# Attention interleaved with a ternary FFN: a logarithm moved behind two exponentials, and softmax denominators taken from sums of four score groups

**Profiler page.** How to read it: one execution, slowest core, us unless ns; L and a number is a source line. 1 busy time by engine, 2 the same in 40 slices (tenths; PEclk the granted TensorE clock), 3 DMA queues, 4 the chain that set the end, 5 groups by cost and what they waited for, 6 DMA issues and landing times.

```text
span 983.5 us, 32845 instructions; the slowest of 8 cores (977.5 to 983.5 us)
## 1 busy us (share of the span) xinstructions
PE 947.0 (96%) x12724; PEld 388.2 (39%) x12724; DVE 695.9 (71%) x995; ACT 627.1 (64%) x739; POOL 27.4 (3%) x54
## 2 busy tenths in 40 slices
PE   2999989999999999999999999999999999999997
PEld 1443433443333333333333333333333333444443
DVE  3758878996677677767766776767676777742587
ACT  1666776776777777777777777777777776034322
POOL 0000000000000000000000000000000000100400
PEclk9999999999999999999999999999999999999999
DMA  8588787763111111121112110211110111542694
GB/s 204 153 227 263 234 274 205 227 222 102 35 45 27 41 46 45 45 46 35 33 45 45 45 46 24 45 45 46 30 49 24 45 46 44 150 117 77 185 319 161
DMA packets 30710, 100.73 MB, mean 102 GB/s; under 512 B 3680, under 2 KB 3680, under 8 KB 30304
## 3 DMA queue, kind: packets, MB, share of 16 engines
q1 hardware_dynamic: 20800, 75.56, 24.6%
q0 software_dynamic: 5152, 14.68, 7.3%
q10 hardware_dynamic: 4608, 8.39, 2.3%
HBM read 96.52 MB, written 8.39 MB: 107 GB/s over the span
## 4 chain that ended last, share of the span: by engine, by line
PE 91%; DVE 3%; issue 3%; DMA 2%; ACT 1%; DVEq 0%; ACTq 0%; POOLq 0%
PE PS L340 40%; PE PS L336 15%; PE PS L454 14%; PE PS L470 14%; PE PS L488 3%; PE PS L369 3%; PE PS L411 2%; DMA arena<-wvb 2%; ACT arena L558 1%; PE PS L392 1%; DVE arena L620 1%; DMA arena<-xP 0%; DVE arena L718 0%; PE PS L402 0%; DVE arena L720 0%
## 5 line engine op out<-in xcount | busy, mean ns | idle before, releaser
L558 ACT ACTIVATE arena<-PS 128x1024 bf16<-128x1024 f32 x512 | 498.8, 1020 | 211.3 <-PE PS L454 211.0
L340 PE MATMUL PS<-arena 128*32 128x512 bf16 x7552 | 449.8, 380 | 0.0
L340 PEld LDWEIGHTS PS<-arena 128*32 128x32 bf16 x7552 | 203.3, 97 | 204.7 <-issue 1.1
L454 PE MATMUL PS<-arena 64*128 64x512 bf16 x1024 | 160.6, 382 | 6.3 <-ACT arena L558 3.4
L470 PE MATMUL PS<-arena 128*32 128x512 bf16 x2048 | 157.6, 384 | 0.0
L336 PE MATMUL PS<-arena 128*128 128x512 bf16 x672 | 151.3, 379 | 0.0
L711 DVE TENSOR_TENSOR arena<-arena 128x1024 bf16<-128x1024 bf16 x200 | 136.3, 682 | 0.4 <-ACT arena L558 0.4
L665 DVE TENSOR_SCALAR arena<-PS,arena 128x512 bf16<-128x512 f32 x96 | 71.7, 747 | 54.6 <-PE PS L340 54.5
L700 DVE SCALAR_TENSOR_TENSOR arena<-arena 128x1024 bf16<-128x1024 f32 x64 | 82.2, 1284 | 34.4 <-PE PS L336 24.8
L336 PEld LDWEIGHTS PS<-arena 128*128 128x128 bf16 x672 | 65.6, 98 | 79.5 <-issue 0.7
L454 PEld LDWEIGHTS PS<-arena 64*128 64x128 bf16 x1024 | 32.9, 94 | 123.0 <-issue 122.6
(11 more groups left out here) (50 smaller groups left out, 428.9 us busy)
## 6 DMA issues: line engine op xcount, KB each, us to landing
arena<-w1b SPq DMA_DIRECT2D x16, 1024.0 KB, 7.4
arena<-w1b SPq DMA_DIRECT2D x32, 512.0 KB, 4.1
arena<-w2b SPq DMA_DIRECT2D x16, 1024.0 KB, 7.3
arena<-w2b SPq DMA_DIRECT2D x32, 512.0 KB, 3.9
arena<-xP SPq DMA_DIRECT2D x16, 512.0 KB, 4.5
arena<-xT POOLq DMA_DIRECT2D x32, 256.0 KB, 9.2
outT<-arena ACTq DMA_DIRECT2D x32, 256.0 KB, 4.6
arena<-wvb POOLq DMA_DIRECT2D x2, 1024.0 KB, 15.4
```

Source lines behind the costliest of these rows:

```text
L340: mm = e.matmul(out[32 * q:32 * q + 32, :], stationary[:, c * 128 + 32 * q:c * 128 + 32 * q + 32], moving[c], start=(first and c == 0), st ...
L454: mm = e.matmul(bank(b + hh), kb[hp % 2][rows, kc * 128:(kc + 1) * 128], rhs, start=True, stop=True, tile_position=(64 * hh, 0))
L558: e.activation(out=pt[gi % PR][:], in_=PS[:, b:b + 1024], func=AF.Exp, scale=0.125, bias=-4.0).then_inc(a_exp, 1)
```

**Starting point.**

| | before |
|---|---|
| median of 3 runs | 987.73 us |
| the three runs | 1143.85, 987.73, 983.31 us |
| the profiled execution, its own time | 985.05 us |
| its span on the slowest core | 983.5 us |
| spans of the 8 cores | 977.5 to 983.5 us |
| mean granted TensorE clock of the cores | 0.997 to 0.999 |
| TensorE busy | 947.0 us (96%), 12724 matmuls |
| VectorE busy | 695.9 us (71%), 995 instructions |
| ScalarE busy | 627.1 us (64%), 739 instructions |
| chain that ended last | TensorE 91%, VectorE 3%, issue 3%, DMA 2%, ScalarE 1% |

**Reference program.**

```python
def _quantize(W):
    gamma = jnp.mean(jnp.abs(W))
    return jnp.clip(jnp.round(W / (gamma + EPS)), -1.0, 1.0)

xn = _layernorm(x, axis=-1)
# attention
q = (xn @ Wq.T).reshape(B, T, H, hd)     # k, v in the same way
attn = jnp.einsum('bqhd,bkhd->bhqk', q, k) * scale
attn = attn * pmask[None, None, :, :]    # 1 within a palace, sigmoid(w) elsewhere
attn = jax.nn.softmax(attn, axis=-1)
s = jnp.einsum('bhqk,bkhd->bqhd', attn, v).reshape(B, T, D)
# FFN
h = jax.nn.relu(jnp.einsum('bsd,fd->bsf', xn, _quantize(W1)) + b1)
f = jnp.einsum('bsf,df->bsd', h, _quantize(W2)) + b2
x = x + s * silu(f)
```

**Modification.** Three things. On ScalarE the logarithm of a denominator is issued behind both exponentials of its group and no longer between them. From group 56 on, VectorE adds the sums of two neighbouring groups in place, and a denominator step of TensorE reads two such sums, four groups; it is issued five groups after the first of the four. There are six tiles for sums, where there were four. The second weight block is loaded and quantised two groups later than the first.

```diff
-TR = 4
+TR = 6
...
     if THR_EV.get(_g) == 0:
-        STAGE += [("qz", 0), ("qz", 1)]
+        STAGE.append(("qz", 0))
+    if THR_EV.get(_g - 2) == 0:
+        STAGE.append(("qz", 1))
...
-    DEN = [("raw", g) for g in range(8 * NRAW)] + [("sum", g) for g in range(8 * NRAW, NGR, 2)]
+    DEN = [("raw", g) for g in range(8 * NRAW)] + [("sum", g) for g in range(8 * NRAW, NGR, 4)]
     DEN_AT = {}
     for n, (kind, g) in enumerate(DEN):
-        DEN_AT.setdefault(g + 2 if kind == "raw" else g + 3, []).append(n)
+        DEN_AT.setdefault(g + 2 if kind == "raw" else g + 5, []).append(n)
     DEN_OF = {g: n + 1 for n, (kind, g) in enumerate(DEN)}
 
     def den_end(itp):
 
-        return DEN_OF[8 * itp + (7 if itp < NRAW else 6)]
+        return DEN_OF[8 * itp + (7 if itp < NRAW else 4)]
...
-            last = g % 8 == (7 if kind == "raw" else 6)
+            last = g % 8 == (7 if kind == "raw" else 4)
             if first and itp >= 1:
                 e.wait_ge(v_d, itp)
             if kind == "raw":
                 two = [pt[(2 * g) % PR], pt[(2 * g + 1) % PR]]
             else:
-                two = [tt[g % TR], tt[(g + 1) % TR]]
-                e.wait_ge(v_t, t_at(g + 1))
+                two = [tt[g % TR], tt[(g + 2) % TR]]
+                e.wait_ge(v_f, (g - 8 * NRAW) // 2 + 2)
...
         for g in range(NGR):
             exps(2 * g)
+            exps(2 * g + 1)
             if g >= 8 and g % 8 == 2:
                 ln_den(g // 8 - 1)
-            exps(2 * g + 1)
...
         def tile_sum(g):
             e.wait_ge(a_exp, 2 * g + 2)
             if g - TR >= 8 * NRAW:
-                e.wait_ge(p_d, DEN_OF[(g - TR) // 2 * 2])
+                e.wait_ge(p_d, DEN_OF[(g - TR) // 4 * 4])
             e.tensor_tensor(out=tt[g % TR][:], in0=pt[(2 * g) % PR][:], in1=pt[(2 * g + 1) % PR][:],
                             op=ALU.add).then_inc(v_t, 1)
+
+        def four_sum(g):
+            e.wait_ge(v_t, t_at(g + 1))
+            e.tensor_tensor(out=tt[g % TR][:], in0=tt[g % TR][:], in1=tt[(g + 1) % TR][:],
+                            op=ALU.add).then_inc(v_f, 1)
...
             if g >= 8 and g % 8 == 6:
                 attended(g // 8 - 1)
+            if g >= 8 * NRAW + 2 and g % 2 == 0:
+                four_sum(g - 2)
             for i in GAM_AT.get(g, []):
                 absolute_sum(i)
             if THR_EV.get(g) == 0:
                 quantise(0)
+            if THR_EV.get(g - 2) == 0:
                 quantise(1)
```

More of the change, by code:

```diff
@@ L264, in build_nc @@
     v_u, v_n, v_s, v_t = sem("v_u"), sem("v_n"), sem("v_s"), sem("v_t")
-    v_dc, v_d, v_rc = sem("v_dc"), sem("v_d"), sem("v_rc")
+    v_f, v_dc, v_d, v_rc = sem("v_f"), sem("v_dc"), sem("v_d"), sem("v_rc")
     v_gam, v_gs, v_thr, v_lt, v_qz = sem("v_gam"), sem("v_gs"), sem("v_thr"), sem("v_lt"), sem("v_qz")
```

**Outcome.** Change in run time: -1.5%.

| | before | after |
|---|---|---|
| median | 987.73 us | 969.84 us |
| lowest | 983.31 us | 968.83 us |
| ratio, 95% interval | | 0.9845, 0.9826 to 0.9865 |
| the profiled execution, its own time | 985.05 us | 968.92 us |
| its span on the slowest core | 983.5 us | 967.3 us |

Each median is over five executions, in two of which part of the chip ran slower; the ratio leaves those out, so the ratio and not the difference of the medians is the measure. The kernel is 1.55% faster. The median is 0.16 us under the low end of my range; 0.9845 times the 985.5 us that I started from is 970.2 us.

A forecast was written before the change was run, and what follows sets the result against it. TensorE was taken to set the pace in attention, busy 218.63 of 220 us. From 985.5 us, 11 us for steps and 1 us for logarithm and quantising came off, 2 us of waits were added: 975.5 us, range 970 to 985 us.

The forecast's parts named there:

- A step costs about 0.22 us, and 50 of them 11 us: TensorE's denominator steps in attention: groups with a step last 3.03 us, without 2.81 us; dropping 50 steps saves 11 us.
- The logarithm ... I count 1 us for this and the later quantising together: Idle time before score matmuls, 6.3 us, 3.4 us put down to exponentials, mostly early; both changes together save 1 us.
- I count 2 us of new waits in all: TensorE's denominator steps waiting for VectorE's extra sums where a quantising or moving out of numerators comes before: 2 us lost.
- VectorE rises to about 84%: VectorE in attention: 100 more sums of 0.68 us, 68 us in some 580 us, lift it from 72% busy.
- The stated way to a slower kernel: VectorE late throughout, 50 steps each waiting 0.68 us, 34 us against 12 saved: about 1008 us; slower by over 2%: 0.04.

**Why the direction was right and the predicted gain too small.**

**What the gain is made of.** The kernel took 987.73 us before and 969.84 us after, ratio 0.9845. The main cause is the place of the logarithm: moved behind both exponentials alone, in the kernel before, it brings the time from 984.03 to 976.24 us (ratio 0.9924). Without it the other two parts bring nothing: the changed kernel with the logarithm back between the exponentials takes 987.48 us (ratio 1.0025, 1.0011 to 1.0038). With it they bring the rest. Attention, from the first to the last product with V, in us (core 0 is free of the losses in groups 26 and 50 that come and go from core to core):

| kernel | slowest core | against before | core 0 | against before |
|---|---|---|---|---|
| before | 761.05 | | 758.11 | |
| logarithm moved alone | 751.71 | -9.3 | 750.06 | -8.05 |
| logarithm and later quantising | 749.83 | -11.2 | 749.16 | -8.95 |
| logarithm and steps for four groups | 744.68 | -16.4 | 744.68 | -13.43 |
| all three, the change | 743.77 | -17.3 | 743.78 | -14.33 |
| steps and later quantising, no logarithm | 762.62 | +1.6 | 760.65 | +2.54 |

The work behind attention gives about 1.2 us back (983.5 - 833.67 = 149.8 us before, 967.3 - 816.29 = 151.0 us after, from the last product with V): its one denominator step waits 0.76 us for the last addition.

**"A step costs about 0.22 us, and 50 of them 11 us": right.** With the steps put back to two groups, all else as changed, each plain iteration of eight groups took 0.43 us more, two steps of 0.215 us, which makes 10.8 us for 50. Reading the price of a step from the distance between the scores of a group with one and of a group without was sound; the length of a step in the timeline, 0.39 us, would have given nearly twice as much, since it overlaps what stands beside it.

**"The logarithm ... I count 1 us for this and the later quantising together": this is the step that failed.** The term measured about 8 us for the logarithm and 0.9 us for the quantising. I took the 6.3 us of idle time before score matmuls as all that a late exponential could cost, and most of it as early, beyond the reach of the change. Both were wrong. The logarithm of 0.63 us made the second exponential late, and the second pair of the next scores started 0.30 us late: 0.13 us of idle time, and 0.17 us in which the first pair was still running and counted as busy. In the profile the four score matmuls of that group last 0.91 and not 0.61 us. It comes once in each of the 25 iterations from group 56 on: 7.6 us in 24 of them. When only the logarithm was moved, the same score matmuls were busy for 155.9 and not 160.6 us, and the idle time before them fell from 6.3 to 2.8 us; 3.5 us of idle time thus lay in the steady stage, in waits mostly too short for the profile to name, and only the 3.4 us that it names were mostly early (2.6 us). The Trainium skill says in Perfetto Trace Analysis, section Identifying the Most-Contended Engine, that TensorE's matmul busy share is no good measure of how close one is to the roofline, because pipelined matmuls look smaller. The trace agrees that busy time is no good measure, here in the other direction: 4.7 us of it was waiting. I had the evidence: eight distances between starts in a row show a group of 3.11 us with no step in it. I read three groups, and the logarithm's was not among them.

**The weight of the logarithm depends on VectorE.** With the 100 additional sums the logarithm between the exponentials costs 16.4 us over iterations 7 to 30 (it cost 7.6 us without them): 7.4 us for its length, and 9.0 us in 11 iterations in which a quantising makes the denominators late, the logarithm waits for them (0.82 us in the one shown) and all exponentials wait behind it. The prediction added the parts up, and they do not add: the additions pay only with the logarithm moved.

**"I count 2 us of new waits in all": the right place, a third of the size.** I named the groups where a quantising or the numerators come before the second addition. Of the 25 iterations six have a first group of 3.74 to 3.96 us and not 3.03 us, 5.0 us together; two more groups add 0.4 us and the step behind attention about 1 us, 6.4 us in all. With the six quantisings that fall due in an eighth group done two groups sooner, all six long groups were gone, attention was 5.35 us shorter and the time 964.86 us. With the eviction moved behind the second addition instead, the next unit waited for its eviction nearly as long as the step had (0.46 us where it had been 0.64 us), and the time was 972.04 us: it is the sum of what VectorE owes there, not its order. The forecast that VectorE rises to about 84% was right (186.08 of 220 us, 85%), but the mean did not say which groups would wait.

**The later quantising** is worth 0.9 us of work and waits: with both blocks quantised together again, attention took 744.68 and not 743.77 us. It also takes away the 1.92 us wait in group 26, and behind that wait a unit of 1.91 us took 2.9 to 3.6 us on some cores: on six of eight in the kernel before, on four of eight with both blocks quantised together, on two of eight with the logarithm moved alone, and on none of the 40 cores of the five kernels without the wait (one profiled execution of each kernel). On the slowest core of the kernel before it cost 1.7 us. Another 1.2 us, in group 50 of that core, is of the same kind but not tied to the wait: one core of the changed kernel lost 0.9 us there too. The cause of neither is known.

**The sum.** I had 985.5 - 11 - 1 + 2 = 975.5 us, a gain of 10 us. The profiled executions differ by 16.1 us (985.05 and 968.92 us), and the runs put it together as 10.8 us for the steps, about 8 for the logarithm, 0.9 for the quantising and 2.9 for the two places that come and go, less 6.4 us of new waits. A term that was 8 us too small and one that was 4.4 us too small had opposite signs, and that they partly cancelled is luck; it left a result 5.7 us below the forecast and just under its range. The stated way to a slower kernel, each of 50 steps waiting a whole addition, was far off: seven of the 50 waited for the addition, 0.52 to 0.76 us each, 4.5 us in all.

**What to carry to other kernels.**

On an engine that works strictly in order, put a side task behind the work that the bottleneck waits for, even if the engine is busy only 64% of the time: 0.63 us at the wrong place cost 0.31 us once per 23.7 us. To find such waits, compare the distances between starts over a full period of the schedule: of a wait shorter than one matmul, part counts as busy and the rest can be too short to be named. Before work is moved from the bottleneck to an engine at 72%, add up what that engine owes before each of its deadlines, group by group; here six collisions out of 25 took back half of the 10.8 us, and doing other work two groups sooner gave them back.

**What the runs showed of the hardware that was not expected.**

A unit of 32 matmuls in four strips takes 1.9 us. In the kernel before, the one that follows the 1.92 us wait at group 26 takes 3.25 us (timeline, TensorE):

```profile
148.97 0.40 PE L488 MATMUL PS<-arena 128*32 128x512 bf16 x4 [1.92 <-DVE arena L720]
...
149.28 3.25 PE L340 MATMUL PS<-arena 128*32 128x512 bf16 x32
```

On core 0 of the same execution the same wait is followed by a unit of 1.91 us:

```profile
148.78 0.40 PE L488 MATMUL PS<-arena 128*32 128x512 bf16 x4 [1.92 <-DVE arena L720]
149.02 1.91 PE L340 MATMUL PS<-arena 128*32 128x512 bf16 x32
```

In the changed kernel with both blocks quantised together it is the same: behind the 1.92 us wait the unit takes 1.91 us on the slowest core and 3.54 us on core 2. First the slowest core, then core 2:

```profile
150.56 0.40 PE L488 MATMUL PS<-arena 128*32 128x512 bf16 x4 [1.92 <-DVE arena L725]
150.86 1.91 PE L340 MATMUL PS<-arena 128*32 128x512 bf16 x32
```

```profile
147.08 0.40 PE L488 MATMUL PS<-arena 128*32 128x512 bf16 x4 [1.92 <-DVE arena L725]
147.38 3.54 PE L340 MATMUL PS<-arena 128*32 128x512 bf16 x32
```

In the slow one the weight loads come four at a time with gaps of 0.23 us that the profile puts down to issue and to no semaphore. The slow unit was seen on 12 of the 24 cores of the three kernels that have the 1.92 us wait, and on none of the 40 cores of the five that do not. In group 50 a step is broken by 0.83 us of issue time on the slowest core of the kernel before and by 0.27 us in the one with steps for two groups; such a break is seen on 8 of all 64 cores, one of them in the changed kernel, and the six other cores of the kernel before have none. So neither belongs to one version of the program: they come on some cores of an execution and not on others. No run here isolates the cause. Since the time is that of the slowest core, a difference of one to two us between two kernels can come from neither work nor waits, and comparing all cores shows it.
